# A hybrid attention and expert kernel on one core: the value projection moved to another PSUM bank and another place in the step

**Profile.** One profiled execution on the slowest core, in us unless ns is written; L12 is line 12 of the kernel. 1 busy time (PEld: TensorE's weight loads), 2 busy tenths in 40 slices (PEclk: granted clock), 3 DMA queues, 4 the chain that ended last, 5 costly groups with the idle time before them and its releaser, 6 DMA issues.

```text
span 979.1 us, 33453 instructions
## 1 busy us (share of the span) xinstructions
PE 901.1 (92%) x13102; PEld 472.2 (48%) x13102; DVE 786.2 (80%) x1394; ACT 774.3 (79%) x1299; POOL 666.3 (68%) x1280
## 2 busy tenths in 40 slices
PE   2579999999999999999999999999999998999875
PEld 1234545445545454455545555455554554554433
DVE  1678888898988888888898888888888878778533
ACT  2168888888888898888988888888888887887863
POOL 8455666667775886768676886768688586764441
PEclk9889999999999999999999999999999999999986
DMA  6576545554444544544444454544454444344001
GB/s 186 150 229 203 149 149 167 150 152 143 132 140 129 151 144 110 151 126 143 128 141 141 133 137 124 147 130 140 128 143 129 146 140 140 109 138 127 4 23 44
DMA packets 144716, 132.02 MB, mean 135 GB/s; under 512 B 9616, under 2 KB 127536, under 8 KB 144432
## 3 DMA queue, kind: packets, MB, share of 16 engines
q1 hardware_dynamic: 143456, 128.49, 44.7%
q10 hardware_dynamic: 1104, 1.41, 0.5%
HBM read 73.76 MB, written 55.57 MB: 132 GB/s over the span
## 4 chain that ended last, share of the span: by engine, by line
PE 61%; ACT 15%; DVE 9%; POOL 5%; issue 5%; DMA 3%; POOLq 1%; ACTq 1%; SPq 0%; DVEq 0%
PE values_bank L775 21%; PE ring L790 11%; PE ring L804 10%; ACT probs L670 8%; DVE nmax L599 6%; PE m_bank L915 4%; PE m_bank L968 3%; PE m_bank L950 3%; PE m_bank L927 2%; ACT hT L723 2%; PE m_bank L938 2%; ACT oT L697 2%; ACT L714 2%; DMA k_stack<-scratch 2%; PE ring L841 1%
## 5 line engine op out<-in xcount | busy, mean ns | idle before, releaser
L599 DVE TENSOR_REDUCE nmax<-ring 128x4 f32<-128x1024 f32 x512 | 605.3, 1219 | 91.8 <-PE ring L790 91.2
L670 ACT ACTIVATE probs<-ring 128x1024 f32<-128x1024 f32 x512 | 518.4, 1025 | 51.2 <-PE ring L804 44.2
L775 PE MATMUL values_bank<-probs,values 128*32 128x256 f32 x4096 | 277.2, 384 | 0.9 <-ACT probs L670 0.8
L790 PE MATMUL ring<-k_stack,q_stack 64*128 64x256 bf16 x2048 | 201.5, 277 | 27.9 <-DMA k_stack<-scratch 18.1
L490 POOL TENSOR_SCALAR xy<-x,mv,rstd 128x128 f32<-128x128 f32 x256 | 200.7, 794 | 7.9
L804 PE MATMUL ring<-q_stack,k_stack 64*128 64x256 bf16 x2048 | 189.6, 273 | 9.6 <-DVE nmax L599 8.0
L775 PEld LDWEIGHTS values_bank<-probs,values 128*32 128x32 f32 x4096 | 116.3, 109 | 77.1 <-issue 36.8
L790 PEld LDWEIGHTS ring<-k_stack,q_stack 64*128 64x128 bf16 x2048 | 70.0, 95 | 156.7 <-issue 83.3
L414 POOL TENSOR_SCALAR mparts<-nmax 128x32 bf16<-128x32 f32 x64 | 13.9, 217 | 178.5 <-DVE nmax L599 178.0
L804 PEld LDWEIGHTS ring<-q_stack,k_stack 64*128 64x128 bf16 x2048 | 77.9, 94 | 95.4 <-issue 51.7
L506 POOL TENSOR_TENSOR rest<-qk,parts 128x512 f32<-128x512 f32 x64 | 74.2, 1160 | 5.4
(11 more groups left out here) (102 smaller groups left out, 1028.8 us busy)
## 6 DMA issues: line engine op xcount, KB each, us to landing
q_stack<-scratch SPq DMA_DIRECT2D x128, 256.0 KB
k_stack<-scratch SPq DMA_DIRECT2D x128, 256.0 KB
scratch<-parts SPq DMA_DIRECT2D x128, 192.0 KB, 2.2
scratch<-parts SPq DMA_DIRECT2D x128, 128.0 KB, 2.3
scratch<-parts SPq DMA_DIRECT2D x128, 64.0 KB, 2.5
out<-x SPq DMA_DIRECT2D x16, 256.0 KB, 2.8
x<-in_x SPq DMA_DIRECT2D x3, 768.0 KB, 6.5
q_stack<-maxT SPq DMA_DIRECT2D x128, 12.0 KB
```

The lines of the kernel that those rows point to most:

```text
L599: nc.vector.tensor_reduce(dst, src, axis=AX.X, op=ALU.max, negate=True).then_inc(max_done, 1)
L670: nc.scalar.activation(probs[g % 2][:, c:c + 2, :, :], pair_of("exps", n, p)[:, :, :].rearrange("p x (k q) -> p x k q", k=TILES), ACT.Exp) ...
L775: last = nc.tensor.matmul(values_bank[32 * c:32 * (c + 1), a * TOKENS:(a + 1) * TOKENS], values[turn % RING][:, k, PER_GROUP * g + c, :], ...
L790: last = nc.tensor.matmul(pair_of("scores", turn, p)[:, a, t * TOKENS:(t + 1) * TOKENS], q_stack[z][rows, p, t * P:(t + 1) * P], k_stack[z ...
```

**Timings so far.**

- time, median of 3 runs: 978.38 us (978.36 to 979.65)
- profiled execution: 981.27 us, span 979.1 us, granted clock 0.979
- PE busy: 901.1 us (92%)
- DVE busy: 786.2 us (80%)
- ACT busy: 774.3 us (79%)
- POOL busy: 666.3 us (68%)
- chain that ended last, by engine: PE 61%, ACT 15%, DVE 9%, POOL 5%, issue 5%, DMA 3%

**Reference program.**

```python
x = x + attn_a(layernorm(x))    # q, k, v with bias; scores[0,-1] = scores[-1,0] = -1e9
x = x + ffn(layernorm(x))       # top 2 of 8 experts by the item's mean token
x = x + attn_b(layernorm(x))    # no bias, no mask
x = x + ffn(layernorm(x))

def _attention(x, ...):
    q, k, v = ...                                          # (b, 16, 256, 8)
    scores = jnp.einsum('bhqd,bhkd->bhqk', q, k) * scale
    weights = jax.nn.softmax(scores, axis=-1)
    out = jnp.einsum('bhqk,bhkd->bhqd', weights, v)
    return jnp.einsum('bne,fe->bnf', out.transpose(0, 2, 1, 3).reshape(B, N, E), Wo)
```

**Change tried.** The value projection of turn n+3 goes from slot 4 to slot 2, right behind the query/key projection, and writes `values_bank` instead of `m_bank`; so it leaves the chain of `fill_m`, and waits instead for ScalarE's copy of that bank (`oT_ready`). The bank's next probs product waits for ScalarE's copy of the values out of it. ScalarE's copy goes from slot 3 to slot 1, between the query/key copy and the exponentials of pair 2. In plain steps `exp_side` of pair 4 goes from slot 5 to slot 4, directly behind `max_side` of pair 4, and the second probs product `weigh(n, 1)` stands ahead of `exp_side` of pair 5, next to the output transposes.

```diff
 # ScalarE
+                    if p == 1 and live(n + 3):
+                        act.wait_ge(v_done, (n + 3) + 1)
+                        act.wait_ge(set_up, VALUES_SET)
+                        if live(n - 1):
+                            act.wait_ge(pv_done, (n - 1) * GROUPS + GROUPS)
+                        src = values_bank[:, 0:TOKENS].rearrange("p (b c d) -> p b c d", c=PER_GROUP, d=HEAD)
+                        for g in range(IN_SHARE):
+                            last = nc.scalar.copy(of_group((n + 3) % RING, g)[:, :, :, SUMS * g:SUMS * g + HEAD], src[:, g::IN_SHARE])
+                        last.then_inc(v_ready, 1)
...
-                    if p == 3 and live(n + 3):
-                        act.wait_ge(v_done, (n + 3) + 1)
...
-                        src = m_bank[:, 0:TOKENS].rearrange("p (b c d) -> p b c d", c=PER_GROUP, d=HEAD)
...
 # TensorE, weigh(turn, 0)
+                        if live(turn + 3):
+                            pe.wait_ge(v_ready, (turn + 3) + 1)
...
 # TensorE, behind the query/key projection
+                    if p == 2 and live(n + 3):
+                        wv = projections[(n + 3) // ITEMS][2]
+                        if live(n + 2):
+                            pe.wait_ge(v_ready, (n + 2) + 1)
+                        if live(n - 1):
+                            pe.wait_ge(oT_ready, (n - 1) + 1)
+                        pe.wait_ge(xnT_ready, (n + 3) + 1)
+                        for t in range(TILES):
+                            for cols in QUARTERS:
+                                at = slice(t * P + cols.start, t * P + cols.stop)
+                                last = nc.tensor.matmul(values_bank[cols, t * P:(t + 1) * P], xnT[(n + 3) % 2][:, at], wv,
+                                                        start=(t == 0), stop=(t == TILES - 1), skip_group_check=True)
+                        last.then_inc(v_done, 1)
...
-                    if p == 4 and live(n + 3):
-                        wv = projections[(n + 3) // ITEMS][2]
-                        fill_m(pe, v_ready, (n + 3) + 1)
...
-                    if p == 5 and live(n):
+                    if p == (5 if n in BURSTS else 4) and live(n):
                         exp_side(n, 4)
...
-                    if p == 5 and live(n):
+                    if p == 5 and live(n) and n in BURSTS:
                         exp_side(n, 5)
                     if p == 5 and live(n):
                         weigh(n, 1)
+                    if p == 5 and live(n) and n not in BURSTS:
+                        exp_side(n, 5)
```

More of the change, by code:

```diff
@@ L725, in step @@
                             nc.scalar.activation(spare[:, len(BURSTS) + group:len(BURSTS) + group + 1], bqs[:, :], ACT.Exp)
-                    if p == 3 and live(n + 3):
-                        act.wait_ge(v_done, (n + 3) + 1)
-                        act.wait_ge(set_up, VALUES_SET)
-                        if live(n - 1):
-                            act.wait_ge(pv_done, (n - 1) * GROUPS + GROUPS)
-                        src = m_bank[:, 0:TOKENS].rearrange("p (b c d) -> p b c d", c=PER_GROUP, d=HEAD)
-                        for g in range(IN_SHARE):
-                            last = nc.scalar.copy(of_group((n + 3) % RING, g)[:, :, :, SUMS * g:SUMS * g + HEAD], src[:, g::IN_SHARE])
-                        last.then_inc(v_ready, 1)
                     if p == 4 and live(n - 1):
```

**Predicted.** A once-a-step loop through TensorE, VectorE and GpSimd was taken to bound plain steps: 12.68 + 0.58 - 0.37 = 12.89 us, 51 x 0.21 = 11 us, 978.4 + 11 = 989, taken as 988 us, range 974 to 996.

**Effect.** Run time stayed within half a per cent, down by 0.24%.

The changed kernel takes 977.16 us (median of 20 runs, 973.54 to 980.08), the kernel before, in as many runs beside it, 979.1 us. The ratio is 0.9976 with a 95% interval of 0.9965 to 0.9987: a little faster, 2.3 us. The profiled execution has a span of 976.3 us at a granted clock of 0.978 (979.1 us and 0.979 before).

A forecast was written before the change was run, and what follows sets the result against it.

The forecast's parts named there:

- The loop: Plain steps: a path through TensorE, VectorE and GpSimd, closing once a step, sets the step; 12.68 us becomes 12.89.
- the strongest way to the other side: Plain steps: TensorE's order sets the step and 0.25 us a step comes back, for 966 us; faster had chance 0.21.
- The first term: Value projection on TensorE, moved ahead of the scores of pair 4, enters the loop and adds 0.58 us a step.
- The second term: VectorE's idle time of 0.20 us among the maxima of pairs 4 to 7 goes, shortening the step.
- lies outside this loop: Removed waits of the second output transposes and an isolated group of scores between float32 products only become slack.
- The third: Slack of under 0.1 us at the maxima transposes on TensorE goes, shortening the step.
- 51 steps as one kind: Some 51 plain steps each grow by 0.21 us, 11 us in all.
- I count nothing: Burst steps: ScalarE's copy only changes its place in one unbroken series, so no time was added.

The follow-up runs named there:

- GpSimd relieved: Changed kernel with GpSimd's five operations that split the experts' second biases cut from 128 columns to 16: 972.98 us, ratio 0.9921 against the kernel before.

**Why the prediction was wrong.**

**What was forecast, and what came.** The prediction was 988 us, 1% slower; the kernel became 0.24% faster (ratio 0.9976, 0.9965 to 0.9987). It took one loop as the limit of a plain step: value projection on TensorE, scores of pair 4, VectorE's maxima of pairs 4 to 7, GpSimd's split of the maxima, their transposes on TensorE, and round again. From it it forecast 12.68 + 0.58 - 0.37 = 12.89 us a step. The measured step is 12.60 us.

**The loop is the limit of the changed kernel, but of the kernel before only by a tie.** With four more matmuls (half a value projection) ahead of the value projection in plain steps, a regular plain step (one that is not among the first behind a burst) went from 12.60 to 12.81 us; with the same four matmuls behind the scores of pair 4, outside the loop, it stayed at 12.60. The changed kernel's TensorE stands still ahead of the maxima transposes for GpSimd 36 times between 70 and 900 us (16.1 us), the kernel before 4 times (3.9 us). In a regular step of the kernel before TensorE went into the transposes without a wait, at most 0.02 us later than the split would have let it, so its own order of work and the loop were equally long there. The prediction called it the strongest way to the other side that TensorE's order sets the step, that the loop has more slack, and that 0.25 us a step comes back, for 966 us. TensorE's order did give back more, 0.46 us (median; 0.56 in the one of layer 1), as five plain steps show in which TensorE does not wait for GpSimd before or after (13.28 to 12.82 us). But the loop, at most 0.02 us shorter in regular steps, fell by less, and these steps could not follow. So the forecast took the right limit for the changed kernel and missed that in the kernel before another path was as long.

**The first term was mis-sized: the projection costs the loop 0.25 us, not 0.58 less a 0.1 us wait.** From the query/key projection to the scores of pair 4 a step of layer 2 took 3.53 us before and takes 3.78 to 3.79 us now. The chain of waits of the kernel before and of the changed one prices the projection itself (start us, us, what):

```profile
602.18 0.57 PE m_bank L927 x16
```

```profile
608.38 0.44 PE values_bank L918 x16
```

Between two groups of bf16 scores it took 0.57 us; right behind another float32 product it takes 0.44. And it lies partly in time that TensorE lost before: the scores of pair 3 followed 1.18 us after the query/key projection's start, which takes 1.00 us in the chain, so 0.18 us was a wait for ScalarE's exponentials, where the prediction had 0.1. 0.44 - 0.18 = 0.26, as measured. This is the larger of the two errors: 0.25 us where the prediction had 0.48.

**The second term was mis-sized too, and it takes both to turn the sign.** The prediction gave back only VectorE's shown idle time of 0.20 us. VectorE's run from the maxima of pair 4 to the end of pair 7 went from 5.59 to 5.27 us, 0.32 less. Two parts of the change do this together. The projection moved alone, with the old order of scores and probs product, gave 5.40 us, a step of 12.75 us, and a kernel slower than before (983.0 us, ratio 1.0029, 1.0009 to 1.0048). The new order alone gave nothing either: step 12.73 us in layer 2 and 12.83 in layer 1, 982.15 us, ratio 1.0025 (1.0008 to 1.0041). The prediction filed the reordering under what "lies outside this loop". It doesn't: without it the scores of pair 5 for the exponentials wait 0.38 us for VectorE to free their bank, and the scores of pair 6, which the loop needs, come behind them.

The third, the slack of under 0.1 us that the prediction put at the transposes (0.07 in its sum), was 0.02 at most: from the end of the last maxima to the transposes it is 1.49 to 1.50 us before and 1.49 after. The sum with measured terms is 12.68 + 0.25 - 0.32 - 0.02 = 12.59 us, and 12.60 was measured. With only the projection's cost put right it would be 12.71 us, with only VectorE's run 12.82, both longer than 12.68.

**The steps were counted from one sample.** The sum took 51 steps as one kind, with 12.68 us read in layer 2. In layer 1 the step before was 12.77 us: ScalarE's query/key copy is two operations there, TensorE's output transposes waited for the second one, and the scores of pair 4 came 3.62 us behind the query/key projection instead of 3.53. Now it is 3.79 us in both layers, so the projection costs the loop only 0.17 us in layer 1, and the gain is twice as large there (0.17 us a step, 12.77 to 12.60). Only 28 of the steps are regular. They gain 4.7 us. The five plain steps with the experts' bias products on TensorE gain 2.4 us, through TensorE's order and not through the loop. "I count nothing" for the burst steps was near the truth: +0.44 us for ten of them.

**Main cause.** The kernel is faster because the change shortens both paths that tied for the length of a plain step. It took some 0.46 us out of TensorE's own order of work (an estimate for the regular steps, from the five others in which nothing else sets the length). It also shortened the loop through VectorE and GpSimd, as the projection costs it 0.25 us (0.17 in layer 1) and VectorE's run gives 0.32 us back; the loop is now the longer path, and a regular step ends 0.08 us (0.17 in layer 1) shorter, at 12.60 us. That the loop sets the changed kernel's step is shown by the four added matmuls; that the two paths tied before is read from the trace alone.

The kernel is only 2.3 us faster because the steps that gain, 7.2 us in all, are followed by others that lose more than half of it. In the second plain step behind four of the bursts, GpSimd splits the experts' biases right ahead of the maxima, so the loop meets GpSimd's own queue; that step grew from 12.68 to 13.12 us (+1.8 us for the four). The last eleven steps grew by 2.7 us. With these operations cut to 16 of 128 columns the four steps took 12.61 us, the last eleven were 0.5 us shorter than before instead of 2.7 us longer, and the kernel took 972.98 us (ratio 0.9921, 0.9891 to 0.9951, against 0.9976 for the change).

**The clock in the late steps.** In step 57 TensorE stood still for 2.05 us ahead of the maxima transposes, with GpSimd late (1.54 us before). Right behind it the granted clock fell to half. The view of windows (us of each engine, then PEclk, DMA share, GB/s), the kernel before and then the changed one, each about the 5 us that begin with those transposes:

```profile
861.00:866.00 5.00, 4.68 (x72) 2.68 (x76) 3.28 (x5) 3.75 (x6) 4.72 (x8) 1.00 0.57 151
```

```profile
858.00:863.00 5.00, 4.70 (x62) 2.45 (x64) 1.33 (x2) 2.26 (x4) 4.54 (x7) 0.66 0.58 165
```

The profiled executions had 1.00 and 0.66 there, and steps 57 and 58 grew by 0.98 and 0.77 us, most of the 2.7 us above. Of these 1.75 us the longer wait is 0.5; the rest, some 1.2 us by difference, goes with the clock's fall. With GpSimd relieved these two took 13.56 and 16.91 us, and the clock stayed at 1.00 there. The length of the pause does not decide alone: with the four matmuls added outside the loop the clock fell at the same place behind 1.69 us, while in the kernel before it stayed at 1.00 behind a pause of 1.78 us at 795.85 us. That kernel too had one fall, behind 1.93 us at 826.14 us. The Trainium skill, "TensorE: Matmul & The Clock Gate", Part 1, says that the array's clock has two levels, and that its default is the lower one, which activity lifts; the trace agrees, with a granted clock of 1.00 from 853 to 858 us and of 0.50 from 858.4 to 861.7 us, behind this pause. Whether other executions of the changed kernel lose the clock at that place is open: only profiled ones show it by stage. That the first of the steps measured here begins 1.15 us later, and that what follows the last one is 1.58 us shorter, was not followed either.

**What to carry to other kernels.**

When several engines are each 70 to 90% busy, follow every path that closes once a step, give each its length, and price a move on each of them: the same four matmuls cost 0.21 us a step inside the loop and nothing outside. A path that is taken off the limit only helps as far as the next one lets it: TensorE's order gave 0.46 us, the regular step 0.08. Price work by what it costs at its new place, beside its new neighbours and with the waits there (0.44 us less 0.18 of waiting, not 0.57), and ask of each reordering which bank the moved product needs, since it can hold up work of the loop behind it. Then list the kinds of steps and look in each for the next engine's queue; here steps that meet GpSimd's took back a good part of the gain.

**What the runs showed of the hardware.**

- A group of 16 small float32 matmul records took 0.57 us of TensorE's time between groups of bf16 matmuls and 0.44 us directly behind another float32 product; four more of its matmuls (8 records) added 0.21 us a step.
- TensorE's clock was at half (0.50 from 858.4 to 861.7 us) right behind a pause of 2.05 us. Behind other pauses it fell after 1.69 us in one kernel and stayed at 1.00 after 1.78 us in another.
- A small GpSimd operation got shorter by much less than its columns: cut from 128 to 16 columns, the largest one of the bias split went from 0.43 to 0.21 us, the first one from 0.30 to 0.20 us.
